# Attention and expert kernel: the two halves of the transposed scores issued back to back, the first half of "up" ahead of them

**Profile.** How to read it: one execution, slowest core, us unless ns; L and a number is a source line. 1 busy time by engine, 2 the same in 40 slices (tenths; PEclk the granted TensorE clock), 3 DMA queues, 4 the chain that set the end, 5 groups by cost and what they waited for, 6 DMA issues and landing times.

```text
span 160.0 us, 4000 instructions
## 1 busy us (share of the span) xinstructions
PE 144.9 (91%) x1188; PEld 102.4 (64%) x1188; DVE 113.1 (71%) x366; ACT 102.5 (64%) x262; POOL 107.6 (67%) x190
## 2 busy tenths in 40 slices
PE   7763987898789999999999999999999999997993
PEld 5432464555366767676767676767776776786782
DVE  6688668999979696969696969777777664641211
ACT  3333499988787767878767676767757466355440
POOL 7229994798999969797949495858282855646110
PEclk9998589999999999999999999999999999999999
DMA  5996435321634363535272626261617145065331
GB/s 151 292 317 215 152 114 208 136 70 39 220 119 165 71 214 99 188 86 199 78 211 71 212 77 213 59 229 46 239 35 238 54 153 172 11 181 174 99 121 37
DMA packets 20229, 23.07 MB, mean 144 GB/s; under 512 B 3952, under 2 KB 15600, under 8 KB 20208
## 3 DMA queue, kind: packets, MB, share of 16 engines
q1 hardware_dynamic: 18352, 21.93, 42.9%
q10 hardware_dynamic: 1856, 0.88, 2.2%
HBM read 12.58 MB, written 2.10 MB: 92 GB/s over the span
## 4 chain that ended last, share of the span: by engine, by line
PE 66%; DVE 15%; POOL 9%; issue 4%; ACT 3%; DMA 2%; SPq 1%; ACTq 0%; POOLq 0%; DVEq 0%
PE bank_q L737 18%; PE bank_e L698 8%; PE bank_g L628 8%; PE bank_f L698 7%; PE bank_a L671 4%; DVE negmax L826 4%; PE bank_a L617 3%; PE bank_e L724 3%; PE bank_a L660 3%; PE bank_g L660 3%; PE bank_f L677 2%; DMA ew<-in_experts 2%; POOL xn L374 2%; PE bank_f L712 2%; POOL heads_n L405 2%
## 5 line engine op out<-in xcount | busy, mean ns | idle before, releaser
L737 PE MATMUL bank_q<-ew,hid_t 128*128 128x128 f32 x256 | 35.1, 281 | 0.5 <-ACT hid_t L526 0.5
L737 PEld LDWEIGHTS bank_q<-ew,hid_t 128*128 128x128 f32 x256 | 30.9, 191 | 1.8 <-issue 1.2
L414 POOL TENSOR_TENSOR x_b<-x,ew 128x256 f32<-128x256 f32 x16 | 11.7, 729 | 22.9 <-DMA ew<-in_experts 22.9
L374 POOL TENSOR_SCALAR xn<-x,mv,rstd 128x128 f32<-128x128 f32 x32 | 25.3, 799 | 1.7
L526 ACT ACTIVATE hid_t<-bank_e,ew 128x256 f32<-128x256 f32 x32 | 13.5, 480 | 9.9 <-PE bank_e L698 9.9
L405 POOL TENSOR_TENSOR heads_n<-heads_t,inv_sum 128x256 f32<-128x256 f32 x16 | 10.1, 630 | 11.6 <-DVE inv_sum L898 11.6
L698 PE MATMUL bank_e<-xn_t,ew 128*128 128x256 f32 x64 | 17.7, 399 | 0.0
L847 DVE TENSOR_TENSOR x<-bank_a,x_bo 128x256 f32<-128x256 f32 x16 | 6.7, 420 | 15.0 <-PE bank_a L671 15.0
L628 PE MATMUL bank_g<-probs_t,v_all 128*32 128x256 f32 x256 | 17.1, 385 | 0.0
L698 PE MATMUL bank_f<-xn_t,ew 128*128 128x256 f32 x64 | 16.6, 381 | 0.1
L891 DVE STREAM_TRANSPOSE heads_t<-bank_g 128x512 f32<-128x512 f32 x16 | 11.4, 715 | 3.8 <-PE bank_g L628 3.1
(11 more groups left out here) (86 smaller groups left out, 374.5 us busy)
## 6 DMA issues: line engine op xcount, KB each, us to landing
q_stack<-q_parts SPq DMA_DIRECT2D x48, 128.0 KB, 2.7
ew<-in_experts SPq DMA_DIRECT2D x16, 320.0 KB, 3.3
ew<-in_experts SPq DMA_DIRECT2D x16, 258.0 KB, 2.6
out_y<-y_sb SPq DMA_DIRECT2D x16, 128.0 KB, 3.3
x_sb<-in_x SPq DMA_DIRECT2D x2, 768.0 KB, 6.7
k_stack<-k_parts SPq DMA_DIRECT2D x6, 128.0 KB, 2.9
k_stack<-k_parts SPq DMA_DIRECT2D x3, 256.0 KB, 2.8
cst<-in_consts ACTq DMA_DIRECT2D x1, 260.0 KB, 3.5
```

The lines of the kernel that those rows point to most:

```text
L374: nc.gpsimd.tensor_scalar(xn2[:, par, q, :], x1[:, n % NX, q, :], mv2[:, par, q, 0:1], rstd2[:, par, q, :], ALU.subtract, ALU.mult).then_i ...
L414: nc.gpsimd.tensor_tensor(x1_b2[:, n % 2], x1[:, n % NX], b2_of(n).unsqueeze(1).to_broadcast([P, QT, D]), ALU.add).then_inc(x1b2_done, 1)
L737: mm = nc.tensor.matmul(bank_q[:, 0, q * P:(q + 1) * P], hid_t[:, n % 2, c, q * P:(q + 1) * P], w2_of(n, c), start=(c == 0 and q == 0), st ...
```

**Old kernel.**

| | before |
|---|---|
| median of 3 runs | 161.77 us |
| profiled execution, its own time | 161.8 us |
| its span (first to last instruction) | 160.0 us |
| TensorE busy (matmuls) | 144.9 us, 91% |
| VectorE busy | 113.1 us, 71% |
| GpSimd busy | 107.6 us, 67% |
| ScalarE busy | 102.5 us, 64% |
| mean granted TensorE clock | 0.979 of full speed |
| share of TensorE in the chain that ended last | 66% |
| idle of TensorE ahead of the matmuls of `project_o` | 0.4 us, 2 times, released by VectorE |

**Reference program.**

```python
x = x + cross_attention(layernorm(x), ctx)     # 16 sequences of 256 tokens, D = 128, 16 heads of 8, 64 keys
scores = mean_over_tokens(x) @ Wr + br         # x normalised; 8 experts
top1 = argmax(scores)                          # one expert for a whole sequence
h = relu(x @ W1[top1] + b1[top1])              # 128 -> 512
x = x + h @ W2[top1] + b2[top1]                # 512 -> 128
```

**Patch.** In TensorE's program the first half of `scores_t` moves from ahead of the first half of `up` to behind it. No instruction is added or taken away, and no wait is changed; the other engines' programs stay as they are.

```diff
                 if t == -1:
                     project_bv()
-                if live(t - 1):
-                    scores_t(t - 1, 0)
                 if live(t - 5):
                     up(t - 5, 0)
                 if live(t - 1):
+                    scores_t(t - 1, 0)
                     scores_t(t - 1, 1)
                 if live(t - 2):
                     project_o(t - 2)
```

**After the run.** Slower: a run takes 1.3% more time than it did.

The kernel after took 164.31 us (median of 4 runs, 164.13 to 164.42) against 162.06 us before: a ratio of 1.0134, with a 95% interval of 1.0111 to 1.0158. It is 1.3% slower.

What follows compares the result with a forecast made beforehand. The prediction took TensorE to bound the steps in which both attention and experts run. A `project_o` 0.27 us later in 12 steps gives 3.2 us: 161.8 + 3.2 = 165.0 us, range 162.6 to 166.6.

Steps and rivals of the forecast that it cites:

- TensorE sets the length of a step, so what it waits for counts in full: In steps running both attention and experts, TensorE's matmuls stand without a gap and the other engines wait for it.
- The exponential of bank a will end after TensorE has finished both halves of the scores, and the projection waits: At `project_o`: exponential of bank a ends at 55.03, scores at about 54.76, so `project_o` starts at 55.13 instead of 54.86.
- the release: Between the end of bank a's exponential and the start of `project_o`: about 0.1 us, an estimate.
- The saving is 0.10 us a step, from the first half of `up`: First half of `up`, now ahead of the scores: about 0.96 us instead of 1.06; 0.1 us saved per step.
- The projection begins 0.27 us later, in 12 steps: `project_o` starts 0.27 us later in 12 steps (t = 5 to 16), shifting what follows on TensorE; 3.2 us in all.
- No second wait arises: At the product with V: the four exponentials end near 56.6, before it, so TensorE should not wait again there.
- The way to the other side: At `project_o`: bank a freed early, 0.1 us saved per step outweighs the wait, about 160.6 us; faster by over 0.5%: 0.08.

**Why the prediction held, and which of its terms did not.**

The main cause of the measured 1.3%: with the first half of `up` in front of the scores, the exponential of bank a starts so late that the projection of the attention output, which overwrites bank a, waits 0.54 us for it in each of 11 steps, 5.9 us in all. The wait costs 0.57 us a step, and the new order gives back 0.39 us elsewhere. The runs that show it: with that output in another bank from step 5 on, and the new order kept, the kernel took 159.89 us, where the kernel before took 162.26 us beside it; with 0.11 us of other work moved into the wait from step 5 on, the steady step fell from 8.30 to 8.19 us and the kernel took 163.29 us.

- **TensorE sets the length of a step, so what it waits for counts in full.** Right. Steps before were 8.11 us, with TensorE's matmuls one behind another without a gap; the change, with its one new wait, made them 8.30.
- **The exponential of bank a will end after TensorE has finished both halves of the scores, and the projection waits.** Right. Times are best counted from the start of the projection of the queries (`project_q`), with which this part of the step begins: at 52.41 before, from where the forecast reckoned, and at 52.58 after. The exponential ended 2.52 us behind it (55.10; forecast 2.62) and the projection of the attention output began 2.66 us behind it (55.24; forecast 2.72). For the release the prediction had put in 0.1 us without a row for it; it was 0.14.
- **The saving is 0.10 us a step, from the first half of `up`.** This term was mis-sized. The part of the step from the projection of the queries to the second half of `up` took 3.11 us before and 2.72 us in the new order with the output in another bank, so the saving is 0.39 us: 0.10 in the projection of the queries (0.53 to 0.43), 0.10 in the first half of `up` (1.06 to 0.96), and about 0.2 where the halves of the scores follow each other (together 0.86 us before, 0.66 us with no wait behind them). The prediction had the halves at their old price of 0.43 us each. It saw the cost of a change of form at one of the places and did not count the changes between 128 rows and 64 rows of the array: four before (into and out of each half of the scores), two after (into the first half and out of the second).
- **The projection begins 0.27 us later, in 12 steps.** Measured 0.19 us a step (8.11 to 8.30). The prediction had 0.37 us of waiting (54.76 to 55.13) less 0.10 of saving. The wait cost 0.57 us (2.72 us for this part of the step without it, 3.29 with it), and the saving was 0.39. The two errors are linked. The 0.2 us saved in the scores made the wait longer by as much, since it does not bring the exponential of bank a forward: that began 0.53 us after the first scores, before as after. What reached the step is the 0.10 us of the projection of the queries, which stands ahead of the scores: 0.27 less 0.10 is 0.17. There were 11 such steps, not 12: in step 5 the projection waits for VectorE's transposed heads (1.0 us), so the exponential isn't what holds it there. Step 5 itself grew by only 0.10 us (7.19 to 7.29 from one projection to the next). The span grew by 2.2 us instead of the 3.2 forecast.
- **No second wait arises.** Right in this kernel: the fourth exponential ended at 56.57, 3.99 us after the start of the projection of the queries (4.19 forecast), and the product with V started at 57.27 without idle time. It was near, though: with the attention output in another bank, the scores for the maxima came 0.08 us later behind `up` than before. The likely reason, which the profile does not name, is the third exponential, which ended 0.24 to 0.26 us ahead of them.
- **The way to the other side, that the bank comes free before the recorded end of the exponential.** It did not happen: the weight load of the projection starts at 55.21, 0.11 us after that end at 55.10.

The Trainium skill, in "TensorEngine Tiling (Array Packing)", section "Key Properties", says that changing the tiling mode drains TensorE. The trace agrees, with weight loads that stand idle for 0.33 us ahead of each group of scores that follows another form, and 0.39 us a step saved by two changes fewer.

Two things stay open. The saving in step 5 could not be told from that step's other waits. And the cost of a change of form was not measured alone; 0.2 us is half of what two changes fewer saved.

**What to carry to other kernels.**

Work moved together to save changes of matmul form is moved away from what hid its consumers. Count the changes of form, and then look at who next writes the banks that the group fills: here 0.39 us was won and 0.57 lost a step. Of the time won, the 0.2 us that lay between the last input of the exponential and the projection that waits for it only made the wait longer. With the group placed one item earlier, so that `up` stands between it and the next writer of bank a, the same packing made the kernel 2.5% faster (158.30 us). And an edit that frees a bank must be looked at in the short steps of filling too, where the new wait can be worse than the old.

**What the hardware showed that was not expected.**

- A change between matmuls over 128 rows and over 64 rows costs about 0.2 us (0.39 us for two), on both sides of it: the last matmuls of the old form take about 0.1 us longer to the next start, and the weight load of the new form is not made early. With matmuls of one form, the load ran 0.1 to 0.2 us ahead.
- Moving the output of the projection to another bank, with a wait for the maxima in place of the one for the exponential, made the old order 1.7% slower (164.71 us), with the steady steps unchanged at 8.11 us. Most of it lies in three of the first steps, each about 0.6 us longer, in which the projection now stands idle for 0.81 to 0.87 us for VectorE's fourth maximum.
